# Causal attention on one core: scores with queries on rows, row sums on VectorE in place of products with ones, and one transpose of the probabilities

## The diff under test

The operands of the score products are exchanged: the block-diagonal tile is now made of the keys (`kb`), and the queries are the weights, so that the queries stand on rows and the keys of each head along a row. VectorE then clips and masks, sums each head's 32 keys with a reduction, inverts the 128x16 sums, scales the probabilities, and turns them with one transpose of 128x512 in blocks of 32x32 into `ex_t`, from which the strips are copied as before. The products with ones are gone, with the 128x512 reciprocal, ScalarE's copy to `ot` and GpSimd's two operations; the values leave PSUM once as the high part (ScalarE) and once as the low part (VectorE), from two banks in turn. The order of ScalarE's list changes with it. The hunk that only renames semaphores is left out.

```diff
--- before.py
+++ after.py
@@ -1080,25 +1080,25 @@
         (xt2_hi, xt2_lo), (xt3_hi, xt3_lo) = ((w["split_hi"][:, k], w["split_lo"][:, k]) for k in range(2))
         BT = P // S
 
-        qb = sb("qb", [P, C, TILES * BT, P])
-        k, v = w["v"][:], sb("v", [P, TILES, D])[:]
-        ex = sb("ex", [P, H, S])
+        kb = sb("kb", [P, C, TILES * BT, P])
+        q, v = w["v"][:], sb("v", [P, TILES, D])[:]
+        ex = sb("ex", [P, 2, H, S])
+        den = sb("den", [P, 2, H])
+        ex_t = sb("ex_t", [P, H, S])
 
 
         pr = (sb("pr", [P, H, P]), xn3.rearrange("p t (h q) -> p (t h) q", q=P))
-        ot = sb("ot", [P, 2, C, P])
-        rden = sb("rden", [P, 2, SUP])
 
 
         E_LOW, E_HIGH = math.exp(-10.0), math.exp(10.0)
         causal = sb("causal", [P, P])
         seen = sb("seen", [P, S])
         pool_gate = sb("pool_gate", [1, 1])
-        ones = sb("ones", [P, DK])
+        ones = sb("ones", [1, 1])
         bf = sb("bf", [P, D])
         ps = ctx.enter_context(nc.psum_tensor("c_ps", [P, 8, 512], F32))
 
-        PROJ, TRN, SC, OT, DEN = (0, 1), (2, 3), (4, 5), 6, 7
+        PROJ, TRN, SC, OT = (0, 1), (2, 3), (4, 5), (6, 7)
         w = dict(w, c_hi=w_hi, c_lo=w_lo, staging=w["staging"] + (
             v, pr[0][:].rearrange("p (c h) q -> p c (h q)", c=C), xn3))
 
...
@@ -1141,7 +1141,7 @@
         def spread(copy, b, t):
 
             r = slice(b * S, (b + 1) * S)
-            return copy(pr[t % 2][r, :, r], ex[r])
+            return copy(pr[t % 2][r, :, r], ex_t[r])
 
         def steps(eng, step):
             step(0, prev=False)
@@ -1188,23 +1188,20 @@
         @block.gpsimd
         def _(pool):
             for g in range(C):
-                pool.memset(qb[:, g], 0.0).then_inc(zeroed, 1)
-
+                pool.memset(kb[:, g], 0.0).then_inc(zeroed, 1)
+
+
+            pool.wait_ge(w["x2_stored"], 16 * QUADS)
             pool.memset(causal[:], E_HIGH).then_inc(consts, 1)
             pool.memset(ones[:], 1.0).then_inc(consts, 1)
             pool.wait_ge(consts, 2)
             pool.affine_select(out=causal[:], in_=causal[:], compare_op=ALU.is_ge, fill=0.0, base=0,
-                               pattern=[[1, P]], channel_multiplier=-1).then_inc(consts, 1)
+                               pattern=[[-1, P]], channel_multiplier=1).then_inc(consts, 1)
             pool.wait_ge(consts, 3)
-
-            blocks = causal[:].rearrange("p (b q) -> p b q", q=S)
-            pool.affine_select(out=blocks, in_=blocks, compare_op=ALU.is_ge, fill=0.0, base=0,
-                               pattern=[[-S, P // S], [0, S]], channel_multiplier=1).then_inc(consts, 1)
-            pool.wait_ge(consts, 4)
             for b in range(BT):
                 r = slice(b * S, (b + 1) * S)
                 pool.tensor_copy(seen[r], causal[r, r]).then_inc(consts, 1)
-            pool.wait_ge(consts, 8)
+            pool.wait_ge(consts, 7)
             pool.wait_ge(bf_in, 16)
             pool.wait_ge(w_lo_done, 5)
             pool.memset(pr[0][:], 0.0).then_inc(pr_zero, 1)
@@ -1218,19 +1215,8 @@
                 if prev:
                     add_bias(s - 1)
                     pool.wait_ge(t3_mm, s * 4)
-                    pool.tensor_tensor(pool_gate[:], ones[0:1, 0:1], ones[0:1, 0:1], ALU.mult)
+                    pool.tensor_tensor(pool_gate[:], ones[:], ones[:], ALU.mult)
                 pool.memset(xn3, 0.0).then_inc(pr_zero, 1)
-                def o_low(t):
-                    pool.wait_ge(o_hi, s * 4 + (t + 1))
-                    pool.tensor_tensor(xt3_lo[:, :, t * P:(t + 1) * P], ot[:, t % 2],
-                                       xt3_hi[:, :, t * P:(t + 1) * P].bitcast(F32), ALU.subtract).then_inc(o_lo, 1)
-
-                for t in range(TILES):
-                    pool.wait_ge(den_done, s * 4 + (t + 1))
-                    pool.wait_ge(o_raw, s * 4 + (t + 1))
-                    o = ot[:, t % 2].rearrange("p c q -> p (c q)")
-                    pool.tensor_tensor(o, o, rden[:, t % 2], ALU.mult).then_inc(o_done, 1)
-                    o_low(t)
 
             steps(pool, step)
             for h in range(2):
@@ -1252,45 +1238,42 @@
                     act.wait_ge(qkv_mm, s * 12 + (n + 1))
                     bank = ps[:, bank_of(n), :]
                     if n < 4:
+
                         if n == 0:
-                            wait(act, pv_mm, s * 16)
+                            wait(act, pv_mm, s * 4)
+                        i = act.activation(q[:, n, :], bank, ACT.Copy, scale=SCALE)
+                    elif n < 8:
                         if not prev:
-                            act.wait_ge(zeroed, n + 1)
+                            act.wait_ge(zeroed, n - 3)
                         for j in range(HG):
                             r = slice(j * DK, (j + 1) * DK)
-                            i = act.activation(qb[r, n, :, j * S:(j + 1) * S],
-                                               bank[r].rearrange("p (u q) -> p u q", q=S), ACT.Copy, scale=SCALE)
-                    elif n < 8:
-                        i = act.copy(k[:, n - 4, :], bank)
+                            i = act.copy(kb[r, n - 4, :, j * S:(j + 1) * S],
+                                         bank[r].rearrange("p (u q) -> p u q", q=S))
                     else:
                         i = act.copy(v[:, n - 8, :], bank)
                     i.then_inc(qkv_evac, 1)
 
                 def o_high(t):
-                    act.wait_ge(o_done, s * 4 + (t + 1))
+                    act.wait_ge(pv_mm, s * 4 + (t + 1))
 
                     if prev:
                         act.wait_ge(ffn_mm, s * 4 + (t - 3))
-                    act.copy(xt3_hi[:, :, t * P:(t + 1) * P], ot[:, t % 2]).then_inc(o_hi, 1)
-
-                def o_out(t):
-                    act.wait_ge(pv_mm, s * 16 + (4 * t + 4))
-                    wait(act, o_lo, s * 4 + (t - 1))
-                    act.copy(ot[:, t % 2].rearrange("p c q -> p (c q)"), ps[:, OT, :]).then_inc(o_raw, 1)
+                    act.copy(xt3_hi[:, :, t * P:(t + 1) * P],
+                             ps[:, OT[t % 2], :].rearrange("p (c q) -> p c q", q=P)).then_inc(o_hi, 1)
 
                 def exps(t):
                     act.wait_ge(sc_mm, s * 4 + (t + 1))
 
-                    wait(act, pr_dve, s * 4 + t)
-                    wait(act, pr_act, s * 12 + 3 * t)
-                    act.activation(ex[:].rearrange("p h q -> p (h q)"), ps[:, SC[t % 2], :],
+                    wait(act, turned, s * 4 + (t - 1))
+                    act.activation(ex[:, t % 2].rearrange("p h q -> p (h q)"), ps[:, SC[t % 2], :],
                                    ACT.Exp).then_inc(exp_done, 1)
 
                 def spreads(t):
                     if t == 0:
                         act.wait_ge(pr_zero, s + 2)
-                    act.wait_ge(clipped, s * 4 + (t + 1))
-                    wait(act, pv_mm, s * 16 + (4 * t - 4))
+                    act.wait_ge(turned, s * 4 + (t + 1))
+
+                    wait(act, pv_mm, s * 4 + (t - 1))
                     for b in range(BT - 1):
                         spread(act.copy, b, t).then_inc(pr_act, 1)
 
@@ -1305,27 +1288,23 @@
                     if not prev and n in (3, 7):
                         self_weight_high(act, w, 3 + (n == 7))
                 exps(0)
+                evac(9)
                 spreads(0)
-                evac(9)
                 exps(1)
-                o_out(0)
+                o_high(0)
+                evac(10)
                 spreads(1)
-                evac(10)
                 exps(2)
+                o_high(1)
+                evac(11)
                 spreads(2)
-                o_high(0)
-                o_out(1)
-                evac(11)
                 exps(3)
+                o_high(2)
+                high2(0)
                 spreads(3)
-                o_high(1)
-                o_out(2)
-                high2(0)
+                o_high(3)
                 high2(1)
-                o_high(2)
-                o_out(3)
                 high2(2)
-                o_high(3)
                 high2(3)
 
             for c in range(C):
@@ -1370,23 +1349,39 @@
                 dve.tensor_tensor(res[:, t, :], ps[:, PROJ[1], :], res[:, t, :], ALU.add).then_inc(y_done, 1)
 
             def step(s, prev=True, more=True):
-                def divide(t):
-
-                    dve.wait_ge(pv_mm, s * 16 + (4 * t + 4))
-                    wait(dve, o_done, s * 4 + (t - 1))
-                    dve.reciprocal(rden[:, t % 2], ps[:, DEN, :]).then_inc(den_done, 1)
-
-                def mask(t):
+                def probabilities(t):
+
+                    e, d = ex[:, t % 2], den[:, t % 2]
                     dve.wait_ge(exp_done, s * 4 + (t + 1))
-                    dve.scalar_tensor_tensor(ex[:], ex[:], E_LOW, seen[:].unsqueeze(1).to_broadcast([P, H, S]),
+                    dve.scalar_tensor_tensor(e, e, E_LOW, seen[:].unsqueeze(1).to_broadcast([P, H, S]),
```

(60 more changed lines are left out.)

## What the kernel has to compute

```python
x = x + xattn(_layernorm(x), ctx_1024, ctx_1024, mask, Wq, bq, Wk, bk, Wv, bv, Wo, bo)
# _L0_attn_ref, on xn = _layernorm(x):
qkv = jnp.einsum('btd,ed->bte', xn, Wqkv).reshape(b, t, 3, H, DK).transpose(2, 0, 3, 1, 4)
q, k, v = (qkv[0], qkv[1], qkv[2])
scores = jnp.einsum('bhtd,bhsd->bhts', q, k) * SCALE
scores = jnp.clip(scores, -10.0, 10.0)
scores = scores + jnp.triu(jnp.full((t, t), NEG), k=1)[None, None, :, :]
attn = jax.nn.softmax(scores, axis=-1)
out = jnp.einsum('bhts,bhsd->bhtd', attn, v).transpose(0, 2, 1, 3).reshape(b, t, d)
x = x + jnp.einsum('btd,ed->bte', out, Wout)
x = x + layernorm(x) @ W[idx] + b[idx]
```

## Where the time went without the edit

| what | value |
|---|---|
| time, median of 3 runs | 2422.79 us (2421.78 to 2422.91) |
| profiled execution's own time | 2422.8 us |
| its span | 2421.1 us |
| mean granted TensorE clock | 0.991 |
| TensorE busy | 2371.5 us, 98% |
| VectorE busy | 1520.6 us, 63% |
| ScalarE busy | 1340.7 us, 55% |
| GpSimd busy | 721.3 us, 30% |

### Its profile

The page is one execution under the profiler, slowest core; times in us unless marked ns, Lnnn a source line. Parts: engine busy times, 40 slices in busy tenths (PEclk is TensorE's granted clock), DMA queues, the critical chain, the costliest instruction groups (busy, mean ns, idle before and its releaser), DMA issues. The chain is left out here.

```text
span 2421.1 us, 78251 instructions
## 1 busy us (share of the span) xinstructions
PE 2371.5 (98%) x30240; PEld 2144.1 (89%) x30240; DVE 1520.6 (63%) x4410; ACT 1340.7 (55%) x3106; POOL 721.3 (30%) x555
## 2 busy tenths in 40 slices
PE   6999999999999999999999999999988999999998
PEld 5889999999999999999999999999976888888886
DVE  7756665666666666666666666666655666555546
ACT  3456665666665656655656656556645444444442
POOL 0034234324324323323323323423412222222222
PEclk9999999999999999999999999999998999999999
DMA  5432112112112112112112222211222011111101
GB/s 179 156 96 79 64 58 77 63 56 78 63 56 74 64 60 78 61 59 74 61 63 65 70 63 63 71 63 56 78 68 97 28 44 53 52 35 43 43 24 47
DMA packets 80785, 162.44 MB, mean 67 GB/s; under 512 B 10196, under 2 KB 26580, under 8 KB 80724
## 3 DMA queue, kind: packets, MB, share of 16 engines
q1 hardware_dynamic: 80724, 161.59, 20.4%
HBM read 136.39 MB, written 25.17 MB: 67 GB/s over the span
## 5 line engine op out<-in xcount | busy, mean ns | idle before, releaser
L175 POOL TENSOR_TENSOR split_lo<-raw,split_hi 128x512 fp32r<-128x512 f32 x256 | 336.3, 1333 | 1206.6 <-DVE raw L159 1181.2
L681 ACT ACTIVATE b_sm<-b_sm,b_rinv 128x256 f32<-128x256 f32 x512 | 219.0, 500 | 204.2 <-DVE b_rinv L761 204.2
L673 ACT ACTIVATE b_sm<-b_sm,b_low 128x257 f32<-128x257 f32 x512 | 254.9, 500 | 135.5 <-DVE b_low L747 135.4
L747 DVE CUSTOM_DVE_ANT_0 b_sm<-b_ps,b_mask 128x257 f32<-128x257 f32 x512 | 189.8, 421 | 185.9 <-issue 185.9
L957 PE MATMUL b_ps<-split_hi,wk_hi 128*128 128x256 f32 x1024 | 291.9, 285 | 3.1 <-DVE b_kt L900 3.1
L957 PE MATMUL b_ps<-wv_hi,split_hi 128*128 128x256 f32 x1024 | 292.8, 286 | 0.0
L957 PE MATMUL b_ps<-wv_lo,split_hi 128*128 128x256 f32 x1024 | 287.6, 281 | 0.0
L957 PE MATMUL b_ps<-wv_hi,split_lo 128*128 128x256 f32 x1024 | 287.0, 280 | 0.0
L957 PE MATMUL b_ps<-split_hi,wk_lo 128*128 128x256 f32 x1024 | 287.0, 280 | 0.0
L957 PE MATMUL b_ps<-split_lo,wk_hi 128*128 128x256 f32 x1024 | 286.5, 280 | 0.0
L691 ACT COPY b_pt<-b_ps 128x512 f32<-128x512 f32 x256 | 137.9, 591 | 248.6 <-PE b_ps L1001 248.6
(11 more groups left out here) (205 smaller groups left out, 6335.5 us busy)
## 6 DMA issues: line engine op xcount, KB each, us to landing
raw<-ctx_dram SPq DMA_DIRECT2D x128, 514.0 KB, 4.1
b_mask_raw<-mask_dram SPq DMA_DIRECT2D x256, 64.2 KB, 1.9
a_x<-x_dram SPq DMA_DIRECT2D x8, 1024.0 KB, 5.4
b_qt<-q_scratch SPq DMA_DIRECT2D x64, 128.0 KB, 2.1
b_x<-x_dram SPq DMA_DIRECT2D x32, 256.0 KB, 4.4
x_scratch<-b_x SPq DMA_DIRECT2D x32, 256.0 KB, 2.1
raw<-x_scratch SPq DMA_DIRECT2D x8, 1024.0 KB, 5.5
raw<-x_scratch SPq DMA_DIRECT2D x32, 256.0 KB, 2.6
```

The lines of the kernel that those rows point to most:

```text
L175: pool.tensor_tensor(w["x_lo"][par][i], w["x_sum"][i], w["x_hi"][par][i].bitcast(F32), ALU.subtract).then_inc(w["x_lo_done"], 1)
L673: act.activation(sm[:, h, g, :], sm[:, h, g, :], ACT.Exp, bias=low[:, h, g:g + 1], scale=-1.0, accum_out=rsum[:, h, g:g + 1]).then_inc(exp ...
L681: i = act.activation(sm[:, h, g, 0:NK], sm[:, h, g, 0:NK], ACT.Copy, scale=rinv[:, h, g:g + 1])
L747: dve.tensor_tensor_reduce(sm[:, h, g, :], ps[:, SC[g], 0:KEYS], mask[:, h, :], -1.0, FAR, ALU.add, ALU.min, low[:, h, g:g + 1]).then_inc( ...
```

## Measured

Slower: a run takes 0.96% more time than it did.

The changed kernel takes 2442.60 us (median of 5 runs, 2439.66 to 2450.69) where the kernel before takes 2421.78 us (median of 5, 2419.95 to 2422.91): the ratio is 1.0096, with a 95% interval of 1.0075 to 1.0116. It is slower, by some 21 us. The profiled execution was one of the two longer ones, 2448.81 us, with a granted clock of 0.987; the others showed up to 0.993.

A forecast was written before the change was run, and what follows sets the result against it. In the causal-attention stage TensorE was taken to set the time. Seven steady steps at +2.1 us made +14.7, the first step added about 1.5, the tail gave back about 0.5: +16 us, so 2439 us, range 2431 to 2449.

The forecast's parts named there:

- The main cause: Steady steps, three tiles each: next v block's evacuation ahead of the strip copies makes values wait 1.83 us, net +0.96 us.
- The saving: Causal-attention stage, TensorE: half of 64 records per tile go, 0.87 us on 32 tiles, 28 us if nothing waits.
- VectorE's longer chain: Each tile: sum, small reciprocal, scaling and transpose add 2 to 3 us, fitting within about 5.6 us of other products.
- The steady step: Seven steps: three tiles lose 0.96 us each, the fourth saves 0.8 us; +2.1 us a step, +14.7 us in all.
- The first step: First step of the causal-attention stage: no feeds cover the VectorE chain, which adds about 1.5 us.
- The opposite outcome named in the forecast: Whole kernel: if strips did not hold values back, half the value work goes, about 2397 us; faster had chance 0.05.

## Review

### Why the prediction came out as it did

The forecast was 2439 us in a range of 2431 to 2449, slower with a chance of 0.90; measured were 2442.60 us. The main cause was named ahead; three smaller terms were missed or mis-sized. The forecast's terms sum to +16 us. The medians differ by 20.8 us, and the trace, of a run 6.2 us above the median, is 25.9 us longer. The shares below are those of the trace; how the median run divides isn't known.

- **The main cause.** ScalarE works its list in order, and the changed list has the evacuation of the next v block ahead of the three strip copies of a tile. That evacuation can't start before the block is done, so the strips end 2.5 us behind the block, and TensorE, which has only the scores (1.0 us) in between, waits 1.63 us (1.88 us in the loop) on three tiles of each step. Shown twice: with the strips put back ahead of the evacuation and all else of the change in place, the kernel took 2397.67 us instead of 2442.60; with only this order put into the kernel before, it took 2465.29 us instead of 2422.10. The forecast priced a tile's delay at 1.83 us; against the kernel with the strips put back it was 1.84 us in a step written out and 2.1 us in the loop. The Trainium skill, "PSUM — Partial Sum Buffer", section "Engine vs sequencer instructions", says that the queues of ScalarE, VectorE and GpSimd are strictly first in, first out. This trace agrees: ScalarE sat idle for 5.16 us behind a wait, and for the last 1.9 us of it the strips further down its list had their data.
- **The saving was sized right, and was too small.** The forecast took 0.87 us of TensorE per tile for the products with ones. With the order repaired and every value product issued twice, 28.6 us came back, 0.89 us a tile. A gain of 28 us met a loss of 45 us and some 4 us more in the first step.
- **VectorE's longer chain is covered in the steady steps,** as forecast (2 to 3 us added; 2.3 us measured). Without sums, reciprocal and scaling the changed kernel took 2442.43 us, the same, and the waits of the steady steps stayed as long. The transpose of 128x512 took 711 ns against 692 ns for the clip, 19 ns more. The Trainium skill, "Vector Engine (DVE) Microarchitecture Reference", section "The reshape front-end and per-opcode configuration", describes the 32x32 transpose as pipelined to one element per cycle and lane, and the row agrees in that it costs hardly more than a plain pass.
- **The steady step, +2.1 us in the forecast, held only where the steps are written out** (+1.9 us). In the loop it was +2.7 us at the full clock, since each wait was 0.25 us longer: 15 tiles, 3.8 us. This term was missing. TensorE had two more waits, against register values in the loop, to work off behind the one that came last. With the wait for the strips moved to the last place the start of the values behind the last strip went from 0.35 to 0.14 us in the loop, and the kernel to 2438.40 us.
- **The clock was not in the forecast either.** In three loop steps of the changed kernel's trace the granted clock of the step was 0.98, and in each the value products of the third tile and the product behind them ran partly at 1.2 instead of 2.4 GHz, right behind a wait of 1.88 us, for 1.5 us more each and 4.6 us in all. The two runs of 2448.81 and 2450.69 us had a granted clock of 0.987, the three of 2439.66 to 2442.60 us one of 0.990 to 0.993. Why it fell behind some of these waits and not behind others stays open.
- **The first step, +1.5 us in the forecast, was +5.6 us in the trace.** The forecast's term was VectorE's chain, which no product of the step before covers there. It was sized about right: the values of the fourth tile waited 1.28 us for strips that hung on the transpose, and with sums, reciprocal and scaling left out they didn't wait. Overlooked was what moves ahead of the cast of the last weight, on which the first values hang through VectorE and GpSimd: the four 32-row copies that build the block-diagonal tile stand in k (blocks 4 to 7) and no longer in q (blocks 0 to 3), so the last four are right ahead of this cast.

The chain in the kernel before (start, duration, what), and in the changed kernel:

```profile
1830.27 24.13 PE c_ps L73 x96
1854.42 0.59 ACT v L1264
1855.01 1.81 ACT wo_hi L187
1856.85 2.30 DVE wo_lo L193
```

```profile
1829.65 25.41 PE c_ps L73 x96
1855.09 0.57 ACT c_kb L1250
1855.67 0.58 ACT c_kb L1250
1856.26 0.58 ACT c_kb L1250
1856.85 0.58 ACT c_kb L1250
1857.45 1.91 ACT wo_hi L187
...
1867.41 1.94 PE c_ps L1525 x32
1869.34 4.78 PE c_ps L73 x12
```

Counted from the first product, the cast starts after 27.8 us and not 24.7, 3.1 us later. The copies are 1.8 us of this: 2.39 us lie between the last product and the cast, and 0.61 us before. The other 1.3 us lie in the products: 13 of their 96 rows ran at half rate at the start of the phase, and 7 in the kernel before. The copies aren't the cause of that, since three traces with the same copies (sums left out; strips' wait last; values twice) have 24.0 to 24.1 us for these products; it is a difference between single executions. The first values then come behind an idle stretch of 3.32 us, and the product behind them takes 4.78 us where it takes 2.99 us at the full clock. In the kernel before, the half-rate stretch fell on values and ones (3.3 us where 1.74 are usual), so this adds only 0.5 us: the second tile's scores start 44.5 us after the first product, and 40.9 us before the change. The remaining 2.0 us lie in the rest of the step, where two tiles wait 1.63 us each for the order of ScalarE's list, less 0.87 us saved on each tile, and the fourth waits its 1.28 us.

The opposite outcome named in the forecast, 2397 us if the strips did not hold the values back, is what the change gives once they don't: 2397.67 us. That it is met so closely is in part luck: the trace of that kernel has a first step 3.8 us longer than the kernel before, where the forecast had 1.5 us; 1.4 us of that are products at half rate at its start.

### What to carry to other kernels

When work leaves the engine that sets the time, look at once at what its next instruction waits for, and at the place of that operation in the other engine's list: an operation whose input comes late must not stand ahead of one whose input is ready and whose output is needed first. Here three swapped pairs of lines turned a loss of 21 us into a gain of 24 us, and 1.7 us of extra passes per tile on an engine with slack cost the steady steps nothing. Where an engine waits for several semaphores in a loop, where the waits are against registers, put the one that comes last in the last place: here the values started 0.21 us sooner for it. In the steps written out this gained nothing (0.04 us later).

### What the runs showed that was not expected

- Waits that are already fulfilled aren't free when they stand behind the one that comes last: the values started 0.35 us behind the last strip in the loop, 0.10 us where the waits are against constants. With the strips' wait in the last place it was 0.14 us in both.
- The half-rate stretches behind waits in the loop: 3 of 15 such places in the changed kernel's trace (waits of 1.88 us), 3 of 15 in the trace without sums and scaling (the same waits), 1 of 15 in the kernel before with the new order, none in the trace where they are 1.68 us, none in a steady step of the kernel with the strips first, where TensorE never waits. These are one trace each, so that 1.68 us is short enough isn't shown.
- A reciprocal is dear: 3.36 us for 128x512 from PSUM, where a subtraction of that shape that reads PSUM takes 0.69 us. Still the 3.36 us cost the steady steps of the kernel before nothing, since they lay beside TensorE's work.
